# Decoder layer on one core: query tiles taken in a mixed order, and score memory kept apart from constants and scratch

## The diff under test

ORDER says which query tile stands at which place: 0, 5, 3, 2, 7, 11, 14, 1, 8, 12, 6, 9, 13, 4, 10, 15. Steps, buffers and semaphores are numbered by place, and rows of x by ORDER[place]. All plan numbers (TURNS, AT, HEAD, LAG, BEHIND, SIDE) are new, FILL gives each step of the projections of groups 1 to 3 a number of its own, and the list of moves is empty. The constants allf, tri and hot_lo have memory of their own; kv and km lie in XN and carry in GW, not in SC, with waits to match. Cut to its core:

```diff
-TURNS = [10, 10, 10, 13, 7, 8, 13, 8, 11, 10, 9, 11, 10, 11, 11, 43]
-
-AT = {'score': [0, 1, 1, 3],
- 'exp': [6.4, 6.9, 8.5, 8.6],
- 'turn_p': [11.2, 12.6, 14.2, 15.9],
- 'pv': [14.9, 16.2, 18.3, 19],
- 'attn_out': 18.4,
- 'patch': 22.0,
- 'turn_y': 23.1,
- 'h': 25.3,
- 'x2': 25.1,
- 'z': 27.8,
- 'bits': 28.9,
- 'turn_q': 34.4,
- 'ffn': 36.7,
- 'store': 36.6,
- 'gather': 12.9,
- 'top': 3.0}
-
-AT_FIRST = {'score': [4], 'top': 5.9, 'exp': [9.1], 'turn_p': [14.5], 'pv': [22.1], 'attn_out': 24.6}
-
-HEAD = [-52.6, -52.2, -52.1, -49.3, -43.5, -46.0, -41.1, -42.5, -36.8, -42.1, -35.6, -32.7, -30.1, -23.1,
- -22.4, -20.0, -23.9, -21.2, -18.9, -16.2, -14.0, -39.0, -28.1, -23.5, -19.4, -20.3, -23.5, -15.0,
- -4.1, -2.7, -1.5999999999999996, 3.5, -17.6, -9.5, -5.6, 1.6]
-
-LAG = {'PE': {'S': 0, 'T': 0.2, 'pv': 0, 'turn_y': -0.2, 'h': 0.2, 'turn_q': 0.6, 'ffn': 0},
- 'ACT': {'S': -0.4,
+ORDER = [0, 5, 3, 2, 7, 11, 14, 1, 8, 12, 6, 9, 13, 4, 10, 15]
+
+TURNS = [10, 7, 6, 9, 6, 8, 12, 12, 8, 13, 11, 9, 11, 10, 10, 33]
+
+AT = {'score': [0, 2, 3, 4],
+ 'exp': [3.8, 6.9, 8.2, 8.2],
+ 'turn_p': [10.3, 12.5, 14.9, 17.0],
+ 'pv': [15.4, 18.4, 20.0, 21],
+ 'attn_out': 18.8,
+ 'patch': 18.5,
+ 'turn_y': 21.5,
+ 'h': 24.9,
+ 'x2': 24.7,
+ 'z': 29.1,
+ 'bits': 29.1,
+ 'turn_q': 36.1,
+ 'ffn': 37.2,
+ 'store': 35.7,
+ 'gather': 13.4,
+ 'top': 3.8}
+
+AT_FIRST = {'score': [1], 'top': 2, 'exp': [3.2], 'turn_p': [8.0], 'pv': [16.7], 'attn_out': 17.2}
+
+HEAD = [-72.6, -65.7, -65.0, -61.8, -53.7, -56.5, -37.5, -52.6, -41.7, -52.8, -46.9, -36.5, -35.7, -24.2,
+ -32.7, -26.3, -36.1, -22.1, -27.0, -17.0, -14.5, -43.7, -39.6, -38.0, -29.2, -46.7, -33.5, -16.3,
+ -10.3, -9.6, -9.4, -4.7, -25.4, -24.8, -12.7, -9.5]
+
...
-MOVES = {'PE': [[('turn_w', 3, 0), ('fold_b', 0, 0)], [('fold_b', 1, 0), ('turn_w', 3, 0)],
...
+MOVES = {'PE': [], 'ACT': [], 'DVE': [], 'POOL': []}
+
+BEHIND = [49, 49, 48, 52, 52, 52, 57, 50, 43, 40, 38, 33, 33, 26, 21, 19]
+
+FILL = [-2.0, -0.6, 2.1, 3.4, 3.8, 4.7, 5.9, 5.9, 7.5, 9.7, 13.5, 15.2, 17.0, 17.3, 22.0, 22.5, 24.7, 37.6]
+
+SIDE = {'square': [0, 11.2],
+ 'weigh': [22, 32],
+ 'run': [19, 42],
+ 'fix': [40, 60],
+ 'quant': [44, 58],
+ 'sum': [8.0, 20.9],
+ 'count': [21.0, 44]}
 
 
 def chunks_of(i):
 
-    return i // GROUP + 1
+    return ORDER[i] // GROUP + 1
 
 
 def blocks_of(i, j):
 
-    return min(GROUP, i + 1 - GROUP * j)
+    return min(GROUP, ORDER[i] + 1 - GROUP * j)
 
 
 def make_plan(tiles, per):
@@ -237,7 +150,7 @@
 
     begins = [sum(TURNS[:t]) for t in range(tiles)]
     for t in range(tiles):
-        at = AT_FIRST if t < GROUP else AT
+        at = AT_FIRST if chunks_of(t) == 1 else AT
         for j in range(chunks_of(t)):
             for kind in ("score", "exp", "turn_p", "pv"):
                 put(begins[t] + at[kind][j], (kind, t, j))
@@ -259,13 +172,9 @@
             if more:
                 fill[-1] += {0: [("xstat", t, 0) for t in nxt], 1: [("xroot", g + 1, 0)],
                              2: [("xn", t, 0) for t in nxt[:2]], 4: [("xn", t, 0) for t in nxt[2:]]}[m]
-    at = 0
-    for turn, count in enumerate(FILLERS):
-        for k in range(count):
-            for step in fill[at]:
-                put(begins[turn] + FILL_FROM + k * (TURNS[turn] - FILL_FROM) / count, step)
-            at += 1
-    assert at == len(fill)
+    for at, some in zip(FILL, fill):
+        for step in some:
+            put(at, step)
 
     for name, side in (
             ("square", [("square", 0, k) for k in range(per)] + [("patch_rms", 0, 0)]),
...
-        carry = SC[:, 0, 1024:1024 + D]
+        carry = GW[:, 0, :]
...
-        allf = SC[:, 1, S - 2 * P:S - P]
-        tri = SC[:, 1, S - P:S]
+        allf = sb("allf", [P, P])
+        tri = sb("tri", [P, P])
...
-        kv, km = (SC[:, 0, 1024 + 512 * n:1536 + 512 * n].rearrange("p (c e) -> p c e", c=DC) for n in range(2))
+        kv, km = (XN[:, DC * n:DC * n + DC, :] for n in range(2))
...
-        hot_lo = SC[:, 1, S // 2:S // 2 + PER * P // 2].bitcast(BF16).rearrange("p (k r) -> p k r", r=P)
+        hot_lo = sb("hot_lo", [P, PER, P], BF16)
...
-                sp.dma_start(out_t[:, b, :], X[:, b, :]).then_inc(out_stored, 16)
+                sp.dma_start(out_t[:, ORDER[b], :], X[:, ORDER[b], :]).then_inc(out_stored, 16)
...
                     act.wait_ge(patch_pe, 1)
+                    act.wait_ge(t_freed, t_use[("centre", 0, 0)] + 1)
                     act.activation(carry[0:PP, :], Y_B[0:PP, 0:D], ACT.Copy).then_inc(carry_ready, 1)
...
-                    ps, n = take_s(st), blocks_of(a, b)
+                    ps, n, t = take_s(st), blocks_of(a, b), ORDER[a]
                     keep_hot(ps, st)
-                    pe.wait_ge(s_freed, s_use[("proj", a // GROUP, 1)] + 1)
+                    pe.wait_ge(s_freed, s_use[("proj", t // GROUP, 1)] + 1)
                     pe.wait_ge(t_freed, t_use[("turn_x", b, 1)] + 1)
-                    g, r = a // GROUP, slice(a % GROUP * P, (a % GROUP + 1) * P)
+                    g, r = t // GROUP, slice(t % GROUP * P, (t % GROUP + 1) * P)
                     diagonal = b == chunks_of(a) - 1
...
-                    if a < 2:
+                    if a == 0:
                         dve.wait_ge(t_filled, t_use[("turn_w", 3, 0)] + 1)
                     if a >= 2:
                         dve.wait_ge(t_filled, t_use[("turn_p", a - 2, chunks_of(a - 2) - 1)] + 1)
-                    dve.wait_ge(s_freed, s_use[("proj", a // GROUP, 2 + a % GROUP)] + 1)
+                    t = ORDER[a]
+                    dve.wait_ge(s_freed, s_use[("proj", t // GROUP, 2 + t % GROUP)] + 1)
 
                     dve.tensor_scalar(SC[:, a % 2, b * 512:b * 512 + w], S_B[n % S_BANKS][:, 0:w],
-                                      row_term[:, a:a + 1], None, ALU.add, ALU.max,
+                                      row_term[:, t:t + 1], None, ALU.add, ALU.max,
                                       accum_out=cmax[:, a % 2, b:b + 1]).then_inc(s_freed, 1)
...
-                    dve.wait_ge(t_filled, t_use[("turn_w", 3, 0)] + 1)
+                    dve.wait_ge(t_filled, t_use[("turn_x", TILES // GROUP - 1, 1)] + 1)
```

More of the change, by code:

```diff
@@ L48 @@
-HEAD = [-52.6, -52.2, -52.1, -49.3, -43.5, -46.0, -41.1, -42.5, -36.8, -42.1, -35.6, -32.7, -30.1, -23.1,
- -22.4, -20.0, -23.9, -21.2, -18.9, -16.2, -14.0, -39.0, -28.1, -23.5, -19.4, -20.3, -23.5, -15.0,
- -4.1, -2.7, -1.5999999999999996, 3.5, -17.6, -9.5, -5.6, 1.6]
-LAG = {'PE': {'S': 0, 'T': 0.2, 'pv': 0, 'turn_y': -0.2, 'h': 0.2, 'turn_q': 0.6, 'ffn': 0},
- 'ACT': {'S': -0.4,
-         'T': 0,
[L55 to L73, removed]
+ORDER = [0, 5, 3, 2, 7, 11, 14, 1, 8, 12, 6, 9, 13, 4, 10, 15]
@@ new lines @@
+LAG = {'PE': {'S': 0, 'T': 0.0, 'pv': -0.1, 'turn_y': 0, 'h': 0, 'turn_q': 0, 'ffn': 0.5},
+ 'ACT': {'S': -0.1,
+         'T': -0.4,
+         'xn': 0,
+         'exp': 3.2,
+         'turn_y': -1.2,
+         'z': 0.6,
+         'turn_q': -2.0,
+         'ffn': -0.0,
+         'square': 0,
+         'weigh': -5.3},
+ 'DVE': {'S': 0.2,
+         'T': 0,
+         'N': -0.4,
+         'top': 0.9,
+         'turn_y': -0.3,
+         'z': -0.2,
+         'bits': 1.2,
+         'run': 0.9,
+         'fix': 0.5,
+         'quant_k': 3.1},
+ 'POOL': {'N': -0.4,
@@ L74 @@
           'xn': 0,
-          'square': -0.2,
-          'bits': 0,
+          'square': 0.9,
+          'bits': 0.9,
           'store': 0.5,
           'fix': 0,
-          'quant_k': 0,
-          'patch': -0.1,
-          'gather': -0.7}}
+          'quant_k': 0.7,
+          'patch': 1.7,
+          'gather': -2.6}}
 CLASS = {'proj': 'S', 'score': 'S', 'fold_w': 'T', 'turn_w': 'T', 'centre': 'T', 'turn_x': 'T', 'turn_p': 'T',
@@ L94 @@
  'turn_p': [0, 17, 0, 0, 0, 0, 0, 0, 0, 0, 1, 0, 0, 0, 0, 0]}
-MOVES = {'PE': [[('turn_w', 3, 0), ('fold_b', 0, 0)], [('fold_b', 1, 0), ('turn_w', 3, 0)],
[L97 to L163, removed]
-         [('turn_p', 9, 0), ('turn_q', 1, 0)], [('score', 10, 2), ('gather', 6, 0)],
-         [('z', 3, 0), ('ffn', 1, 0)], [('turn_p', 9, 2), ('z', 3, 0)],
-         [('top', 10, 0), ('pv', 9, 0)], [('turn_y', 6, 0), ('x2', 5, 0)],
-         [('score', 11, 2), ('h', 5, 0)], [('turn_p', 10, 1), ('score', 11, 2)],
-         [('score', 12, 1), ('turn_p', 11, 0)], [('x2', 7, 0), ('turn_q', 5, 0)],
-         [('turn_p', 11, 2), ('turn_p', 11, 1)], [('top', 12, 0), ('pv', 11, 1)],
-         [('turn_y', 9, 0), ('score', 13, 0)], [('gather', 11, 0), ('score', 13, 1)],
-         [('turn_p', 12, 1), ('turn_p', 12, 0)], [('score', 13, 2), ('x2', 9, 0)],
-         [('pv', 12, 0), ('turn_p', 12, 2)], [('pv', 12, 1), ('turn_p', 12, 3)],
-         [('score', 14, 0), ('pv', 12, 3)], [('turn_p', 15, 0), ('turn_q', 13, 0)],
-         [('z', 14, 0), ('ffn', 13, 0)]],
- 'POOL': [[('turn_x', 1, 0), ('square', 0, 0)], [('quant_k', 0, 0), ('turn_x', 1, 0)],
-          [('quant_k', 0, 1), ('turn_x', 1, 1)], [('square', 0, 8), ('square', 0, 7)],
-          [('xroot', 2, 0), ('xstat', 11, 0)], [('proj', 1, 1), ('xroot', 2, 0)],
```

(48 more changed lines are left out.)

## The program it belongs to

```python
x = x + attn(layernorm(x))      # Q, K, V = x @ W.T + b; causal softmax(Q K^T / 16) @ V, 2048 x 2048, one head of 256
x = x + cross(layernorm(x))     # rmsnorm(x) @ W_in.T + b_in, plus patch[plug]
#   patch: s_p = a * s_(p-1) + u_p over the 1601 rows of rmsnorm(ctx)[:, :256]
#   plug: number of patch ends (cumsum(lens) - 1) up to the row, minus 1, clipped to 0..1600
x = x + ffn(layernorm(x))       # x and kernel divided by scales, rounded to float8 e4m3, 256x256 product, + bias
```

## Where the time went without the edit

| | before |
|---|---|
| time, median of 3 | 226.41 us |
| the profiled execution's own time | 225.88 us |
| its span | 224.1 us |
| TensorE busy | 191.3 us (85%) |
| VectorE busy | 172.0 us (77%) |
| ScalarE busy | 111.4 us (50%) |
| GpSimd busy | 144.2 us (64%) |
| mean granted TensorE clock | 0.965 of full speed |

### Profiler output for the unedited kernel

How to read it: one execution, slowest core, us unless ns; L and a number is a source line. 1 busy time by engine, 2 the same in 40 slices (tenths; PEclk the granted TensorE clock), 3 DMA queues, 4 the chain that set the end, 5 groups by cost and what they waited for, 6 DMA issues and landing times.

```text
span 224.1 us, 4556 instructions
## 1 busy us (share of the span) xinstructions
PE 191.3 (85%) x1383; PEld 171.1 (76%) x1383; DVE 172.0 (77%) x537; ACT 111.4 (50%) x255; POOL 144.2 (64%) x245
## 2 busy tenths in 40 slices
PE   0698976599369999998999998999999999998811
PEld 0698874488258999897997886989899898898710
DVE  3435378957988998849688999998698988968663
ACT  2413479779536444513534445544555546565201
POOL 8440358999061576436848798888978867846640
PEclk9999999979988999999999999999999999999975
DMA  5999940000000133200200011102101000100100
GB/s 140 323 306 257 125 111 4 0 3 0 0 0 3 33 104 95 67 26 0 70 28 25 23 50 47 42 6 63 57 26 48 25 26 33 42 23 23 47 23 23
DMA packets 10466, 13.16 MB, mean 59 GB/s; under 512 B 2318, under 2 KB 9807, under 8 KB 10320
## 3 DMA queue, kind: packets, MB, share of 16 engines
q1 hardware_dynamic: 8524, 10.52, 17.8%
q0 software_dynamic: 832, 2.10, 2.9%
q10 hardware_dynamic: 1088, 0.27, 0.6%
HBM read 9.14 MB, written 3.74 MB: 57 GB/s over the span
## 4 chain that ended last, share of the span: by engine, by line
PE 56%; DVE 10%; POOL 5%; issue 4%; ACT 3%; POOLq 0%; DVEq 0%; ACTq 0%
PE O_B L881 7%; PE O_B L882 7%; PE O_B L883 7%; PE S_B L881 7%; PE S_B L883 7%; PE S_B L882 7%; PE T_B L984 5%; PE Y_B L1008 2%; PE Y_B L881 2%; PE Q_B L1031 2%; DVE SC L1155 1%; ACT CT L855 1%; PE Y_B L882 1%; PE Y_B L883 1%; DVE stats L1062 1%
## 5 line engine op out<-in xcount | busy, mean ns | idle before, releaser
L881 PE MATMUL O_B<-V,PT_h 128*128 128x258 f32 x136 | 40.5, 298 | 0.6 <-issue 0.4
L882 PE MATMUL O_B<-V,PT_h 128*128 128x258 f32 x136 | 38.5, 283 | 0.0
L883 PE MATMUL O_B<-V,PT_l 128*128 128x258 f32 x136 | 38.2, 281 | 0.0
L811 ACT ACTIVATE PT_h<-T_B 128x512 fp32r<-128x512 f32 (+3 forms) x40 | 20.7, 529 | 23.2 <-PE T_B L984 23.1
L881 PE MATMUL S_B<-XT_h,GT_h 128*128 128x512 f32 (+3 forms) x80 | 31.2, 390 | 0.0
L883 PE MATMUL S_B<-XT_h,GT_l 128*128 128x512 f32 (+3 forms) x80 | 29.6, 370 | 0.0
L882 PE MATMUL S_B<-XT_l,GT_h 128*128 128x512 f32 (+3 forms) x80 | 29.5, 369 | 0.0
L1155 DVE TENSOR_SCALAR_CACHE_REDUCE SC<-S_B,row_term 128x512 f32<-128x512 f32 (+3 forms) x40 | 26.2, 666 | 1.3 <-PE S_B L883 0.7
L700 POOL TENSOR_TENSOR rs<-ve,neg_half 128x1 f32<-128x1 f32 (+1 forms) x36 | 23.1, 642 | 5.4 <-DVE ve L615 2.5
L829 ACT ACTIVATE SC<-SC,nmax 128x512 f32<-128x512 f32 (+3 forms) x40 | 24.8, 652 | 3.4 <-DVE top L1163 3.4
L881 PEld LDWEIGHTS O_B<-V,PT_h 128*128 128x128 f32 x136 | 25.7, 189 | 0.9 <-issue 0.6
(11 more groups left out here) (190 smaller groups left out, 527.1 us busy)
## 6 DMA issues: line engine op xcount, KB each, us to landing
CT<-in_ctx_dram SPq DMA_DIRECT2D x1, 2912.0 KB
out_dram<-X SPq DMA_DIRECT2D x16, 128.0 KB
X<-in_x_dram SPq DMA_DIRECT2D x3, 512.0 KB, 9.2
patch_table<-CT SPq DMA_DIRECT2D x13, 112.0 KB
X<-in_x_dram SPq DMA_DIRECT2D x4, 128.0 KB, 3.2
CT<-in_ctx_dram SPq DMA_DIRECT2D x1, 286.0 KB
SC<-in_L_attn_Wq_dram ACTq DMA_DIRECT2D x1, 256.0 KB, 4.5
SC<-in_L_attn_Wk_dram SPq DMA_DIRECT2D x1, 256.0 KB, 4.9
```

The costliest lines, as they stand in the source:

```text
L811: act.activation(PT_h[:, k % PT_SLOTS, 0:w], T_B[n % T_BANKS][:, 0:w], ACT.Copy).then_inc(t_high, 1)
L881: pe.matmul(ps, st_h, mv_h, start=first, stop=False)
L882: pe.matmul(ps, st_h, mv_l, start=False, stop=False)
L883: return pe.matmul(ps, st_l, mv_h, start=False, stop=last)
```

## Expected

TensorE was taken to bound the second half. Attention ending at 211.5 - 7 - 8 = 196.5 us plus 22.5 us of closings gave a 219 us span and a time of 221.5 us, range 214.5 to 229.

## On the chip

The kernel now needs 2.3% more time.

The changed kernel takes 232.06 us (median of 4 runs, 229.73 to 232.79); the kernel before, run beside it, 226.66 us. The ratio is 1.0227, with a 95% interval of 1.0146 to 1.0308: slower by 1.5 to 3.1%. The profiled executions' spans are 224.1 us before and 230.3 us after.

The account below looks back on a forecast made before the run.

Parts of the forecast that it names:

- tail: After the last attention: four tiles' closing stages, growing from 12.5 by about 14 us less some 4, to 22.5 us.
- end of attention: Last attention, at 211.5 us before: 7 us of idle time recovered and 8 us of work moved behind it, ending near 196.5.
- The middle: From 34 to 60 us: long TensorE work laid beside the patch chain recovers 7 of 8.4 us of idle time.
- some 8 us of TensorE work: Three more tiles close behind the last attention, taking about 3 x 2.6 = 8 us of TensorE work from before it.
- 4.6 us of GpSimd a tile: Each extra closing after attention: five wide GpSimd operations of about 0.7 us and two roots of 0.56, some 4.6 us.
- 4 us of overlap with attention: At the end: some 4 us of the added closings begin while attention still runs.
- The strongest way to the other side: Patch chain still holds VectorE and GpSimd, 2 us recovered, closings don't overlap attention: about 230 us; slower by over 1% 0.26.
- freed score memory: In the idle stretch, 34 to 60 us: it only removes waits; no size of its own given.

## Review

### Why the prediction was wrong

The prediction said 221.5 us, faster by over 1% at 0.58, in a range of 214.5 to 229; the kernel took 232.06 us, 2.3% more than the kernel before beside it.

**The step that failed.** The forecast was a sum: attention ends at 196.5 us, a tail of 22.5 us follows, the span is 219 us. Measured were 199.2, 31.1 and 230.3 us. Of the 11.3 us that were missed 8.6 lie in the tail, where four tiles' closing stages follow the last attention, and 2.7 in the end of attention, as the change recovered 4.2 us of TensorE's idle time ahead of it and not 7.

**The main cause.** As far as the runs show, the change is slower because it empties the list of 175 single moves (78 of them in TensorE's order, 65 in VectorE's) that shift one step of the plan a few places each. With that alone done to the kernel before, it took 233.1 us, a ratio of 1.034, against 1.023 for the whole change. The rest of the change, order, plan numbers and memory together, thus comes out no worse than even; that it is 1% to the good isn't clear of noise, as the two intervals (1.029 to 1.040, 1.015 to 1.031) overlap. The prediction gave the list no term, though the diff deletes it, and it is worth some 7 us. Both large parts matter: without TensorE's moves alone the kernel before took 234.27 us, without VectorE's 230.76. Two things weren't shown. The moves name steps of the old plan, so no run tells what a list made for the mixed order would bring. And the loss looks different in the two kernels: without the moves the kernel before loses it in waits between 60 and 180 us and keeps a tail of 13 us, while the changed kernel is ahead until 180 us and loses in the tail.

**The middle: right in direction, too large.** Of 8.4 us of TensorE idle time from 34 to 60 us 7 were to be recovered. TensorE's busy time there rose from 17.6 to 20.6 us, and up to 180 us by 4.0. A part of that rise is only a slower clock: 0.89 and 0.85 were granted in the two windows, 0.98 and 0.90 before. Up to the end of attention TensorE's idle time fell from 22.9 to 18.7 us, by 4.2. Beside the kernel before without its moves the changed kernel is further ahead, 161.9 us of work up to 180 us against 152.1, but that lead was given back in full behind it: the two spans are 230.3 and 230.1 us. With the tiles put back in natural order and all else kept, the changed kernel took 244.29 us; its plan numbers came with the mixed order, so this shows that the two belong together and not what the order is worth.

**The end of attention: nearly right.** The last values product was forecast to end at 196.5 us; it ended at about 199.2. That some 8 us of TensorE work would move behind it came true: there are 12.9 us of it there, 3.0 before. A part of these 9.9 us is the slower clock, and up to the end of attention the work fell from 188.3 to 180.5 us, by 7.8. That four tiles' closings come after it, read off the plan numbers, was right: TensorE transposes X for the last four places at 200.0, 204.4, 208.6 and 215.2 us.

**The tail: mis-sized by 8.6 us.** Forecast 22.5 us, measured 31.1. The sum counted 4.6 us of GpSimd a tile and left out the gather (1.09 us) and the small operation ahead of each root (2 x 0.2 us); with these it is 6.1 us. It also took 4 us of overlap with attention, and there was none: at 199 us the rounding and the last product of two further tiles were still open, six of these products in all behind the last attention. With both put right, 12.5 and 3 x 6.1 us give 30.8, but that this meets the 31.1 is in part luck, as GpSimd alone doesn't set the tail. With GpSimd's part of the last four closings given to VectorE GpSimd worked 1.1 us after 212 us, and the tail was 33 us, the time 233.52. In the kernel's text a tile's X is transposed only once the tile before has its sum in X. These four transposes stood 4.4, 4.2 and 6.6 us apart, and 4.3, 4.1 and 6.0 us with GpSimd relieved, so the chain of one tile through four engines counts too. From 203.0 us on the tail also ran at the low clock, 1.2 GHz. TensorE had worked 1.9 of the 3.8 us before it fell; the three-pass products, which followed each other every 0.12 us, then came every 0.21, and TensorE's busy time over the execution grew by 2.1 us. What the clock alone adds to the tail wasn't separated.

**The long tail isn't a fault by itself.** With the closings numbered ahead of the last attention it fell from 31.1 to 16.4 us and the time was 233.65 us: up to 180 us TensorE did 6.3 us less, 5.5 us of it after 110 us. From 110 to 212 us it waited 6.1 us, in seven places, for one tile's sum before it could transpose the next; in the changed kernel it is 0.9 us from 110 us to the end of attention. A plan that only shifts the closings as a block trades one loss for another.

**The strongest way to the other side** had 230 us, from a middle that gives back only 2 us and closings that don't overlap the attention. The size was near and the missing overlap is what the runs showed. But the middle gave 4.2 us, the tail, 26.5 us by this account, took 31.1, and the emptied list has no part in it. That the freed score memory "only removes waits in the idle stretch" is not borne out: with memory of their own for the constants alone (kv and km left in the score memory) the kernel before took 226.02 us beside 226.24, no difference.

Why a step that stands a few places early costs time is told in part by the waits. In the kernel before without its moves TensorE stood 1.8 us at the counting product and 1.7 us at the patch chain's product; the first wait is 1.5 us in the kernel before, so only the second is new. The Trainium skill, page "TensorE: Matmul & The Clock Gate", section "Step-by-step: what each phase is for", says that matmuls stay in program order and only weight loads are pulled ahead; the traces agree with it, as no later matmul starts during these waits. On GpSimd as the closings' engine, the page "GPSIMD Engine Reference" of the Trainium skill, section "3.1 Elementwise — side-by-side cycle accounting", has an add of two operands of 2048 elements take 1.96 times as long as on VectorE; here the rounding add of 256 elements took 0.73 us on GpSimd and 0.43 us on VectorE, 1.7 times.

### What to carry to other kernels

When a diff throws away a fitted list beside a visible restructuring, price the list first: drop it alone from the kernel before. In a kernel whose engines run fixed orders, a new order is compared fairly only with an equally fitted one. Here the mixed order with its plan numbers was 9.8 us of TensorE work ahead by 180 us of the old plan without moves, gave that back in the tail (232.06 against 233.1 us), and lost to the fitted plan. And read what stands behind the last piece of the bound engine's work: work pushed there runs with nothing beside it, so it is priced by the whole chain of a tile, every small operation of it, at the clock that TensorE is granted there (0.50 here). A lead of the bound engine half way says little as long as what it left for the end is the slow part.

### What the runs showed of the hardware that wasn't expected

Clearing a stretch of its dense work costs clock there as well: after the last values product the granted clock was 1.00 until 203 us and then 0.50 for the last 27 us, while TensorE worked about 40% of the time in matmuls of 0.3 to 0.5 us on average; in the kernel before the last 12 us had a mean of 0.64. A root of 128 x 1 values on GpSimd takes 0.56 us, nearly as much as the adds of 128 x 256 (0.67 to 0.73), and with two roots a tile it is 1.1 of the 6.1 us of each closing.
